# A transformer layer on one core: the second MLP product in plain fp32, and the MLP's first eleven steps dealt out between the parts of attention's tail

## What was changed

- **ff2 in plain fp32.** The second product takes the gelu's result and the sign matrix as they are, 4 products of 256 columns. `g_hi`, `g_lo`, the fp32r copy of the sign matrix (L590) and their semaphores go.
- **Statistics one step ahead.** Step n computes the statistics of entry n + 3 and not n + 2. DVE's order in a step becomes: xn, h_hi, h_lo, statistics, residual addition.
- **PSUM.** ff1 rotates over three `unit_ps` banks, with a wait per half on the gelus that read them; ff2 has `o_ps[0]` alone; the transposes of n - 2 have `unit_ps[3]` and their own source buffer `z_mlp`; the tail's units have `score_ps[1]` and `o_ps[1]`.
- **Interleaving.** The tail has ten slots. After slot 0 come MLP steps -2 and -1, after slot s >= 1 step s - 1, so steps 0 to 8 stand inside the tail. The tail's units move to slots 5 (`bc` 4, 5), 6 (`bc` 6, 7), 7 (`yT` 0), 8 (`yT` 1) and 9 (`zT`), the reciprocals to slot 3. Step 1 no longer waits for batch 15. The hardware loop over the MLP steps is gone: all steps are written out.

```diff
+TAIL_SLOTS, TAIL_RECIPROCALS_AT = 10, 3
+TAIL_AT = {("bc", 4): 5, ("bc", 5): 5, ("bc", 6): 6, ("bc", 7): 6, ("yT", 0): 7, ("yT", 1): 8, ("zT", 0): 9}
...
+def mlp_step_at(n):
+
+    return Step(n // 2, n % 2, stats=n < B - 3, norm=n < B - 2, mod=-1 <= n < B - 1, ff1=0 <= n < B, ff2=1 <= n <= B,
+                store=n >= 2)
+
+
+def mlp_steps_beside_tail(s, body):
+
+
+    for n in ((-2, -1) if s == 0 else (s - 1,)):
+        body(mlp_step_at(n))
+
+
+def mlp_steps(body):
+
+    for n in range(TAIL_SLOTS - 1, B + 2):
+        body(mlp_step_at(n))
...
-        mlp_xt_ps, mlp_zt_ps, ff1_ps = score_ps[0], score_ps[1], [unit_ps[2:4], unit_ps[0:2]]
+        mlp_xt_ps, mlp_zt_ps, ff2_ps = score_ps[0][:, 0:N], unit_ps[3][:, 0:N], o_ps[0][:, 0:N]
+        tail_ps = [score_ps[1], o_ps[1]]
+
+        def ff1_half(n, k):
+
+            return unit_ps[(2 * n + k // 2) % 3][:, k % 2 * N:(k % 2 + 1) * N]
...
             def mlp_step(st):
-                if st.norm and st.number != -2:
-                    rsqrt(st.count(1, B + 1, 2))
-                if st.ff2:
-
-                    pool.wait_ge(g_hi_ready, st.count(1, 1, -1))
-                    pool.tensor_tensor(g_lo[st.par(-1)][:, 0:3, :], g_sb[st.par(-1)][:, 0:3, :],
-                                       g_hi[st.par(-1)][:, 0:3, :].bitcast(F32), ALU.subtract).then_inc(pool_g_lo_ready, 1)
...
+                if st.stats:
+                    rsqrt(st.count(1, B + 1, 3))
...
             def mlp_step(st):
                 if st.norm and st.number != -2:
-                    statistics(st.count(1, B + 1, 2), st.batch(2))
-                if st.ff2:
-
-                    dve.wait_ge(gelu_done, st.count(KF, 0))
-                    dve.tensor_copy(g_hi[st.par(-1)][:, :, :], g_sb[st.par(-1)][:, :, :]).then_inc(g_hi_ready, 1)
+                    dve.wait_ge(mlp_xt_full, st.count(1, 0, 2))
+                    normalise_tokens(st.count(1, B + 1, 2), st.batch(2))
                 if st.mod:
 
                     dve.wait_ge(mlp_h_ready, st.count(1, 1, 1))
+                    if st.ff1 and st.number != 0:
+                        dve.wait_ge(ff1_done, st.count(1, 0))
...
+                if st.stats:
+                    statistics(st.count(1, B + 1, 3), st.batch(3))
...
                 if st.number == 1:
-                    pe.wait_ge(x2_ready, B)
-                    pe.wait_ge(o_un_ready, B * PAIRS)
+                    pe.wait_ge(o_un_ready, B * PAIRS - 1)
                 if st.ff1:
 
                     pe.wait_ge(mlp_h_lo_ready, st.count(1, 1))
-                    if st.number not in (0, 1):
-                        pe.wait_ge(gelu_done, st.count(KF, 0, -1))
                     for k in range(KF):
...
+                        if k % 2 == 0 and st.number != 0 and (st.number, k) != (1, 0):
+                            pe.wait_ge(gelu_done, KF * (st.number - 1) + k)
+                        pe.matmul(ff1_half(st.number, k), s1t[:, k, :], h_hi[st.par(0)][:, :], start=True, stop=False)
+                        ins = pe.matmul(ff1_half(st.number, k), s1t[:, k, :], h_lo[st.par(0)][:, :], start=False, stop=True)
...
+                    pe.wait_ge(gelu_done, st.count(KF, 0))
+                    if st.number != 1:
+                        pe.wait_ge(mlp_z_ready, st.count(1, 0, -1))
+                    for k in range(KF):
+                        ins = pe.matmul(ff2_ps, s2t[:, k, :], g_sb[st.par(-1)][:, k, :], start=k == 0, stop=k == KF - 1)
                     ins.then_inc(ff2_done, 1)
```

More of the change, by code:

```diff
@@ L175, in units @@
 def units(st, slot):
-    return [(k, u) for k, (s, u) in enumerate(ALL_UNITS) if s == slot and has(st, u)]
+    return [(k, u) for k, (s, u) in enumerate(ALL_UNITS)
+            if has(st, u) and (TAIL_AT[u] if st.tail else s) == slot]
 def slot_order(st, s):
@@ L223, in last_in_bank @@
             return ALL_UNITS[k][1], 0
[L224 removed]
+    if st.number == -1 or st.tail:
         return None
@@ L308, in adaln_layer @@
         s2t = w_all[:, 0:FF].rearrange("p (k f) -> p k f", k=KF)
-        g_sb, g_hi, g_lo = ([part[i][:, :, :, :].rearrange("p c h i -> p (c h) i") for i in range(2)]
-                            for part in (probs, probs_hi, probs_lo))
-        s2r = q_hilo[0][:, 0:2, :].rearrange("p a (b d) -> p (a b) d", b=2)
+        g_sb = [probs[i][:, :, :, :].rearrange("p c h i -> p (c h) i") for i in range(2)]
+        z_mlp = rot_a[0][:, 0:4, :].rearrange("p h d -> p (h d)")
         neg_max = [w_all[:, 2 * FF + i * P:2 * FF + (i + 1) * P] for i in range(4)]
@@ L475, in step @@
             def step(st):
-                for s in range(PAIRS):
+                for s in range(TAIL_SLOTS if st.tail else PAIRS):
                     if st.norm and s == STATISTICS_AT + 1:
@@ L639, in step @@
                         signs()
-                    if st.tail and s == 1:
-                        mlp_steps(act, mlp_step, first=True)
+                    if st.tail:
+                        mlp_steps_beside_tail(s, mlp_step)
             attention_steps(act, step)
-            mlp_steps(act, mlp_step)
+            mlp_steps(mlp_step)
         @block.vector
@@ L700, in unit @@
             def unit(st, place, u):
-                kind, ps, par = u[0], unit_ps[bank(st, place)], st.par(ahead(u))
+                kind, ps, par = u[0], (tail_ps if st.tail else unit_ps)[bank(st, place)], st.par(ahead(u))
                 if kind in ("kt", "qt", "mT", "yT"):
@@ L820, in step @@
                         normalise_tokens(st.count(1, 1, 2), 0 if st.number == B - 2 else st.batch(2))
-                    if st.out and s == RECIPROCALS_AT[1]:
+                    if st.out and s == (TAIL_RECIPROCALS_AT if st.tail else RECIPROCALS_AT[1]):
                         reciprocals(st, 1, -1)
@@ L874, in unit @@
             def unit(st, place, u):
-                kind, ps, par = u[0], unit_ps[bank(st, place)], st.par(ahead(u))
+                kind, ps, par = u[0], (tail_ps if st.tail else unit_ps)[bank(st, place)], st.par(ahead(u))
                 before = last_in_bank(st, place)
+                if st.tail and u == ("bc", PAIRS // 2):
+                    pe.wait_ge(probs_ready, 2 * B * PAIRS)
+                if st.tail and u == ("bc", PAIRS // 2 + 1):
+                    pe.wait_ge(o_un_ready, B * PAIRS)
                 if before and u != ("yT", 1):
```

76 lines of the change are left out of this document (17 added, 59 removed).

## The program it belongs to

```
h = layernorm(x) * (1 + ca) + sa
x = x + ga * attention(h, Wq, Wkv, Wo, bo)
h = layernorm(x) * (1 + cb) + sb
h1 = gelu(einsum('bsd,hd->bsh', h, alpha1 * sign(w1)) + b1)      # 128 -> 512
x = x + gb * (einsum('bsh,dh->bsd', h1, alpha2 * sign(w2)) + b2) # 512 -> 128
```

## Baseline

| | before |
|---|---|
| median of three runs | 764.88 us |
| the profiled execution | 765.28 us, of which the span of its instructions is 763.5 us |
| mean granted PE clock | 0.966 of 2.4 GHz |
| busy: PE, PEld | 685.4 us (90%), 522.9 us (68%) |
| busy: DVE, ACT, POOL | 564.9 us (74%), 555.4 us (73%), 464.9 us (61%) |

### Its profile

How to read it: one execution, slowest core, us unless ns; L and a number is a source line. 1 busy time by engine, 2 the same in 40 slices (tenths; PEclk the granted TensorE clock), 3 DMA queues, 4 the chain that set the end, 5 groups by cost and what they waited for, 6 DMA issues and landing times.

```text
span 763.5 us, 13723 instructions
## 1 busy us (share of the span) xinstructions
PE 685.4 (90%) x3733; PEld 522.9 (68%) x3733; DVE 564.9 (74%) x1227; ACT 555.4 (73%) x1149; POOL 464.9 (61%) x413
## 2 busy tenths in 40 slices
PE   4589999999999999999999999999999999866765
PEld 3466677767777777777776867677767677656654
DVE  5656777777777777787868777777777776549995
ACT  3568878778777777877778787777787878625664
POOL 1548575757575848485766667566666675405554
PEclk9989999999999999999999999999999999968778
DMA  8011111110201111111111101111111111000001
GB/s 233 15 29 31 30 31 29 31 29 16 42 16 28 29 29 29 29 29 29 29 29 29 29 17 27 29 29 29 29 29 30 32 30 30 17 1 22 26 23 41
DMA packets 31577, 24.71 MB, mean 32 GB/s; under 512 B 16688, under 2 KB 26944, under 8 KB 31552
## 3 DMA queue, kind: packets, MB, share of 16 engines
q1 hardware_dynamic: 31552, 24.40, 15.2%
HBM read 4.47 MB, written 2.10 MB: 9 GB/s over the span
## 4 chain that ended last, share of the span: by engine, by line
PE 42%; issue 22%; DVE 17%; POOL 12%; ACT 4%; DMA 1%; DVEq 1%; POOLq 0%; SPq 0%; ACTq 0%
PE unit_ps L933 8%; PE o_ps L979 6%; DVE o_t L737 5%; POOL probs_lo L483 5%; POOL rot_sum L469 5%; PE score_ps L951 4%; PE o_ps L968 3%; PE score_ps L953 3%; PE unit_ps L917 3%; PE unit_ps L906 3%; DVE rot_b L724 2%; POOL qk_rot L473 2%; PE unit_ps L890 2%; DVE w_all L732 2%; PE o_ps L1043 1%
## 5 line engine op out<-in xcount | busy, mean ns | idle before, releaser
L483 POOL TENSOR_TENSOR probs_lo<-probs,probs_hi 128x512 fp32r<-128x512 f32 x160 | 202.3, 1281 | 51.7 <-ACT probs_hi L625 51.7
L469 POOL TENSOR_TENSOR rot_sum<-rot_a,rot_b 128x512 f32<-128x512 f32 (+1 forms) x96 | 106.2, 1107 | 161.5 <-DVE rot_b L724 161.4
L732 DVE TENSOR_REDUCE w_all<-unit_ps 128x2 f32<-128x512 f32 x256 | 166.6, 684 | 14.0 <-PE unit_ps L917 12.8
L622 ACT ACTIVATE probs<-score_ps 128x512 f32<-128x512 f32 x256 | 147.5, 590 | 4.2 <-PE score_ps L953 0.8
L917 PEld LDWEIGHTS unit_ps<-k_hi,q_hilo 128*128 128x128 f32 x512 | 92.2, 191 | 51.3 <-issue 14.5
L473 POOL TENSOR_TENSOR qk_rot<-rot_sum,qk_rot 128x512 fp32r<-128x512 f32 (+1 forms) x96 | 105.3, 1104 | 26.2 <-ACT qk_rot L572 26.2
L737 DVE TENSOR_TENSOR o_t<-o_un,unit_ps 64x256 f32<-64x256 f32 x256 | 106.9, 417 | 17.2 <-PE unit_ps L927 12.9
L917 PE MATMUL unit_ps<-k_hi,q_hilo 128*128 128x256 f32 x512 | 112.4, 303 | 5.2 <-DVE o_t L737 4.4
L906 PEld LDWEIGHTS unit_ps<-ident_r,qk_rot 128*128 128x128 f32 x640 | 93.3, 193 | 30.4 <-issue 17.6
L951 PE MATMUL score_ps<-q_hilo,k_hi 128*128 128x512 f32 x256 | 108.5, 424 | 1.5 <-DMA q_him<-neg_max_t 1.5
L906 PE MATMUL unit_ps<-ident_r,qk_rot 128*128 128x128 f32 x640 | 101.4, 285 | 1.0 <-POOL qk_rot L473 0.8
(11 more groups left out here) (113 smaller groups left out, 1201.9 us busy)
## 6 DMA issues: line engine op xcount, KB each, us to landing
q_him<-q_hilo SPq DMA_DIRECT2D x64, 256.0 KB
out_x<-w_all SPq DMA_DIRECT2D x16, 128.0 KB, 1.8
xa<-in_L_attn_x SPq DMA_DIRECT2D x3, 640.0 KB, 7.7
q_him<-neg_max_t SPq DMA_DIRECT2D x64, 4.0 KB
w_all<-in_L_attn_Wq SPq DMA_DIRECT2D x1, 512.0 KB, 4.1
w_sb<-in_L_ffn_w SPq DMA_DIRECT2D x2, 256.0 KB, 3.1
wo_sb<-in_L_attn_Wo SPq DMA_DIRECT2D x1, 512.0 KB, 7.3
sums<-o_un SPq DMA_DIRECT2D x32, 8.0 KB, 2.0
```

The source lines that it names most:

```text
L469: pool.tensor_tensor(total, rot_a[k % 2][:, 0:heads, :], rot_b[k % 2][:, 0:heads, :], ALU.add).then_inc(rot_summed, 1)
L483: pool.tensor_tensor(probs_lo[s % 2][:, jc, :, :], probs[s % 2][:, jc, :, :], probs_hi[s % 2][:, jc, :, :].bitcast(F32), ALU.subtract).the ...
L622: ins = act.activation(probs[s % 2][:, jc, :, :].rearrange("p h i -> p (h i)"), score_ps[jc][:, :], ACT.Exp, scale=SCALE)
L732: dve.tensor_reduce(neg_max[u[1] // 4][:, first:first + C], ps[:, :].rearrange("p (c j) -> p c j", c=C), AX.X, ALU.max, negate=True).then_ ...
```

## Forecast, written ahead of the run

DVE was taken as the bound at 4.84 us a step. Step 16 at 679.3 + 42.25 - 0.45 + 7.4 = 728.5, plus 6.85, ends the span at 735.35, 28.15 less than 763.5; forecast 737.0 us, range 730 to 740.5 (0.62).

## On the chip

Run time went down by 3.8%.

| | before | after |
|---|---|---|
| median | 765.38 us (4 runs of this comparison) | 736.23 us (735.61 to 737.10, 4 runs) |
| ratio | | 0.9619, 95% interval 0.9594 to 0.9643 |
| span of the profiled execution | 763.5 us | 734.4 us |
| mean granted clock | 0.966 | 0.983 |

The forecast was 737.0 us, 0.8 us too high. Attention's last products start at 663.45 us in the profile before and at 663.57 after, so the 29.1 us of the span all come from the stretch behind them.

A forecast was written before the change was run, and what follows sets the result against it.

The forecast's parts named there:

- The bound and its reason: MLP steady part: DVE sets the pace at 4.84 us a step; xn takes 1048 ns beside POOL's subtraction for g_lo.
- PE's 3.11 us: PE's full-clock work per MLP step afterwards: ff1 0.95, transposes 0.44, ff2 in plain fp32 1.72 us.
- The period: Time of one MLP step after the change: 3.25 us, bounds 3.11 and 3.8, in 13 steps.
- the three near loops: MLP step: PE's work 3.11 us, the PE and ACT loop, the DVE and POOL loop 3.13, all within 0.1 us.
- The shut-out of DVE and POOL: MLP step: by the skill's rule POOL's power keeps its short 0.80 us beside the addition from PSUM, rather than 1.09.
- The clock: PE in the MLP: one low stretch at the start, then the full clock, 1.00 from about 678 us.
- The tail: Tail units inside the MLP, slots 5 to 9: 7.4 us added; 4.3 by PE alone, 10 if ACT and DVE fall behind.
- The end: From the start of step 16 at 728.5 us to the end of the span: 6.85 us.
- A loop that sets the pace: Rival, MLP steps: a loop between engines sets a period of 3.42 to 3.8 us, total 740 to 744; chance 0.17.
- The alternating clock: Rival, MLP steps: PE's clock goes up and down, 4.2 us a step, 12.5 us more, total 749.5; chance 0.13.
- The half clock that stays: Rival, MLP steps: PE stays at the half clock, 6.0 us a step, total 776; chance 0.03.
- The overlap that does not come: Rival, tail: its units still stand apart from the MLP, only the step gains, 20.7 us in all, total 744; chance 0.05.

The follow-up runs named there:

- e4: Changed kernel with one added 128x768 POOL subtraction behind each power, written to memory nobody reads: 749.46 us.
- e7: Changed kernel with ff2 in one-pass fp32r, the gelu's low part left out, and statistics directly behind xn, ahead of h_hi and h_lo: 724.44 us.
- e5: Changed kernel with ff2 as four one-pass fp32r products, the low part of the gelu's result left out: 727.96 us.
- e2: Changed kernel's interleaving and PSUM banks, with the step of before: g_hi and g_lo, eight fp32r products, statistics in the same step: 763.47 us.
- e1: Changed kernel with the tail's units all in one slot behind MLP step 0, as before the change; new step, order and banks stay: 742.39 us.
- e3: Changed kernel with the statistics of entry n + 2 at the start of step n and xn behind h_hi and h_lo, as before: 747.36 us.
- e11: Changed kernel with tail spread over 13 slots, its DVE/ACT work behind the MLP step's, statistics before h_hi, 18 added early PE products, one-pass ff2: 726.00 us.
- e6: Changed kernel with the statistics directly behind xn on DVE, ahead of h_hi and h_lo: 736.65 us.

## Looking back

### Why the prediction was right, step by step

- **The bound and its reason.** Right. e4 puts POOL's subtraction back beside `xn` and gets the 2.02 us pair back. In the kernel before, g_hi starts every 4.84 to 4.87 us from 700.53 to 744.15, at either level of PE's clock, so there DVE and not the clock set the pace.
- **PE's 3.11 us.** Right: ff2's distance from its first record to the next ff1 is 718.35 - 716.81 = 1.54, and the first product of that ff1 is held up (the next follows 0.31 later, not 0.12), which makes 1.73 in all, as the row of L968 gave it.
- **The period.** 3.25 was put for 3.13: 0.12 too much in each of 13 steps, 1.6 us. I gave the three near loops a toll for waiting on each other. The power takes 0.69 and not 0.80, so the loop over DVE and POOL is 3.03, not 3.13. ACT's 3.08, a sum of durations less some 0.1, is 2.73 in e7, where ACT is the bound. Neither held PE up: e5 and e7 show the two at 3.03 and 2.73 once PE is out of the way.
- **The shut-out of DVE and POOL.** The power at 0.69 in every late step beside an addition from PSUM is what the Trainium skill's "SBUF — State Buffer", section "Who interferes with whom", leads one to expect; the trace agrees.
- **The clock.** Right: low at 668 to 675, full from 676 on. The half clock there came behind PE waits of 1.41 and 0.32 us, less than the 2 us that I had read off the kernel before; it was forecast from that kernel's low stretch at the same place. ff1 of step 1 was put at 670.9 (670.93), of step 2 at 676.0 (676.03), of step 3 at 679.3 (679.15).
- **The tail.** 7.4 us were put for it. From ff1 of step 3 at 679.15 to that of step 9 at 705.85 are 26.70 us, less 6 x 3.13 makes 7.9. The sum left the two slots of `bc` on PE out (0.43 us each here) and had the two waits for `xn` 0.4 too long. The waits are where the sum had them: 1.18 and 1.20 us for `xn` in steps 4 and 5, 0.62 for z in step 7.
- **The end.** 6.85 us were put behind the start of step 16; from the end of ff2 of step 15 at about 727.4 it is 7.0.
- **What cancelled.** The period (1.6 us too much) and the tail (0.5 too little) leave the 0.95 us by which the span was overstated, with some tenths from the start and the end. So the closeness of the total is in part luck: by the period alone it would have been 1.6 us too high.
- **The rivals.** A loop that sets the pace: not here, though it is next. The alternating clock: not here; e2 is the case in which it comes, with PE busy 17.12 of 26. The Trainium skill's case ("TensorE: Matmul & The Clock Gate", section "A second HAM failure mode: psum-queue depth-cycling") did not show, neither here nor in e4 with 1.1 us gaps. The half clock that stays: not seen. The overlap that does not come was put at 744; e1 is that kernel, and it took 742.39.
- **What the prediction didn't see.** It priced the statistics ahead as a term of one loop. e3 shows that they save 1.3 us in late steps but 9.0 beside the tail, with `xn` at the head of DVE's step and so out of the turn between PE and DVE. The forecast of steps 4 and 5 was right because it followed the new order; that the order is what the overlap lives on I learned from e2 and e3.

### What to carry to other kernels

Plain fp32 on an engine with slack can be cheaper than splitting in front of it: 0.8 us more a step on PE took 1.0 us of splitting off DVE and, with POOL's share of it gone, 1.4 us of waiting out of `xn`. Laying one phase's tail beside another's loop pays little if two engines have to take turns for it: the same overlap was worth 6.2 us in the changed step, with `xn` at its head on DVE, and 1.9 in the step of before, with `xn` at its end. That step differs in more than this place; e3, which moves only the statistics and `xn`, loses 6.55 us in steps 4 and 5. Work out such a turn (engine A's unit behind its step, engine B's answer ahead of its own) as a loop of its own, and again after each change of the bound, as e11 shows.

### What the runs showed of the hardware that I had not expected

- The clock stayed full in e4 with PE busy 13.55 of 18 us, while before the change it was 0.84 with 7.06 of 10 busy. The traces differ in PE's single waits. In e4 each step has one of 1.1 us. Before the change they differ, and between 700 and 746 us the clock falls only behind those of 2.1 to 2.2 us and not behind those of 0.8 to 1.5: it is 0.50 in 720 to 722 and in 730 to 732. No run varied the waits alone. The timeline of PE before:

```profile
718.55 0.44 PE L1028 MATMUL score_ps<-ident,xn 128*128 128x128 f32 x2 [2.15 <-DVE xn L670]
...
723.40 0.44 PE L1028 MATMUL score_ps<-ident,xn 128*128 128x128 f32 x2 [0.76 <-DVE xn L670]
...
728.24 0.43 PE L1028 MATMUL score_ps<-ident,xn 128*128 128x128 f32 x2 [2.13 <-DVE xn L670]
```

- The same wait of PE was not followed by a fall of the clock at the same distance. At the start of the MLP PE waits 1.41 us for `xn` in the changed kernel and in e6 alike. In the changed kernel the wait ends at 667.15, and the mean clock is 0.62 in 668 to 670. In e6 it ends at 668.34, two more of 1.19 and 0.96 us follow, and the clock is 1.00 until 672 and 0.53 in 672 to 674. PE alone in e6, by stretches of 2 us:

```profile
668.00:670.00 2.00, 0.47 (x3) 1.00 0.04 4
...
672.00:674.00 2.00, 1.67 (x8) 0.53 0.00 0
```
